# First loads, splits and constants of three attentions moved into the stage in front of each; the windowed attention's first maxima in two halves

## The edit

- `project` takes programs of the stage behind it, run on each engine once the output chunk that they read is written.
- In the windowed attention the masks, the sink row, the constants, the first queries and the first keys (now straight from SBUF, where they took the way through DRAM) are loaded and split inside `project`; the three other key groups are stored to DRAM there too, and the stage between the two is gone. Of the 16 maxima segments of batch 0, eight (`HEAD`, token blocks 0 to 3) come ahead of its first scores; the other eight (`LATE`) follow between its scores, with a second round of row maxima, and the 16 segments of batch 1 start two steps later. The first queries' rests move from VectorE to GpSimd.
- In the causal attention the placement matrices are made on GpSimd in `norm`, and the first two high parts and rests and the masks at the end of `project`; four matmuls that only kept TensorE busy go.
- `out_product` loads and splits its first weights at the end of the attention, has no matmuls that zero its banks, splits its input in halves of 512 tokens and adds half by half. The bias of zeros in layer 1 goes.
- `norm` of layer 1 uses room in the tile of queries and keys.

```diff
+         tensor=None, room=None):
+        sq = sb("sq", [P, DC, T]) if room is None else room[:, 0:DC, :]
...
@@ project @@
-            before, fill=None, added=None):
+            before, fill=None, added=None, sync=None, gpsimd=None, scalar=None, vector=None):
...
+        def written(eng, c):
+            eng.wait_ge(out_done, 2 * c + 10)
...
+            if vector is not None:
+                vector(dve, written)
             if v_bias is not None:
                 dve.wait_ge(vb_in, 16)
...
@@ attend_causal @@
+        def masks_in(sp, written):
+            sp.dma_start(mk_raw[:, :, :], masks_dram[:, :, 0:2 * P + 64]).then_inc(c_in, 16)
+        def high(act, c):
+            act.activation(HI[c // 2][:, c % 2, :], qk[:, c, :], ACT.Copy).then_inc(hi, 1)
+        def low(eng, c, done):
+            eng.wait_ge(hi, c + 1)
+            eng.tensor_tensor(LO[c // 2][:, c % 2, :], qk[:, c, :], HI[c // 2][:, c % 2, :].bitcast(F32),
+                              ALU.subtract).then_inc(done, 1)
+        def first_high(act, written):
+            for c in range(2):
+                written(act, c)
+                high(act, c)
+        def first_low(dve, written):
+            low(dve, 0, lo[0])
+        def constants(pool):
+            pool.memset(put[:, :, :, :].bitcast(F32), 0.0).then_inc(made, 1)
+            pool.wait_ge(made, 1)
+            columns = core.ident[:, :].rearrange("p (n v u) -> p v u n", v=4, u=2)
+            for kind, places in enumerate(PLACES):
+                rows = put[:, kind, :, :].rearrange("p v (u n) -> p v u n", u=2)
+                for s in places:
+                    pool.tensor_scalar(rows[:, :, :, 16 * s:16 * s + 16], columns, 1.0, None,
+                                       ALU.mult).then_inc(made, 1)
+            pool.tensor_tensor(one_row[:, :], core.ident[:, 48:49], core.ident[:, 112:113], ALU.add).then_inc(made, 1)
+        def masks(pool, written):
+            low(pool, 1, lo_again)
+            pool.memset(mpos[:, :, :, :].bitcast(F32), 0.0).then_inc(made, 1)
+            pool.wait_ge(c_in, 16)
+            pool.tensor_copy(mk[:, :, :], mk_raw[:, :, :]).then_inc(made, 1)
+            pool.tensor_scalar(nident[:, :], core.ident[:, :], -1.0, None, ALU.mult).then_inc(made, 1)
+        before(constants, sync=masks_in, gpsimd=masks, scalar=first_high, vector=first_low)
...
-            for x in range(4):
-                pe.matmul(core.bank[5][:, :], core.ident[:, :], qk[:, 0, half(x % 2)], start=True, stop=True)
-            pe.wait_ge(made, 3)
-            others(head[:1])
-            pe.wait_ge(keys_made, 3)
-            others(head[1:4])
-            pe.wait_ge(made, 5)
-            others(head[4:])
+            others(head)
...
-            high(0)
-            high(1)
-            act.wait_ge(cleared, 1)
-            columns = core.ident[:, :].rearrange("p (n v u) -> p v u n", v=4, u=2)
-            for kind, places in enumerate(PLACES[2:4]):
-                rows = put[:, 2 + kind, :, :].rearrange("p v (u n) -> p v u n", u=2)
-                for s in places:
-                    act.activation(rows[:, :, :, 16 * s:16 * s + 16], columns, ACT.Copy).then_inc(keys_made, 1)
-            act.wait_ge(made, 4)
...
-            dve.tensor_scalar(put[:, :, :, :], core.zero_r[:, 0:1].bitcast(F32).unsqueeze(1).unsqueeze(1)
-                              .to_broadcast([P, 4, 4, P]), 1.0, None, ALU.mult).then_inc(cleared, 1)
-            for c in range(2):
-                dve.wait_ge(hi, c + 1)
-                dve.tensor_tensor(LO[0][:, c, :], qk[:, c, :], HI[0][:, c, :].bitcast(F32),
-                                  ALU.subtract).then_inc(lo[0], 1)
-
...
@@ attend_window @@
+    HEAD = ((0, 1), (3, 4), (6, 7), (8, 9))
+    LATE = (((2,), (5,), (10, 11)), ((12, 13), (14, 15)))
+    FIRST = [k for g in HEAD for k in g] + [k for gs in LATE for g in gs for k in g]
...
+        each = (3, 3, 2, 2, 2, 2, 2, 0) if n else (0, 0, 3, 3, 4, 4, 2, 0)
+        k0 = sum(each[:j])
+        return range(k0, k0 + each[j])
...
+        def load_queries(sp, n, a):
+            for r in range(4):
+                r0 = 64 * (r % 2) + 32 * a
+                sp.dma_start(st_q[32 * r:32 * r + 32, a, :], qk[r0:r0 + 32, n, :]).then_inc(q_in[a], 16)
+        def first_in(sp, written):
+            sp.dma_start(mk_raw[:, :, :], masks_dram[:, 0:2 * MW].rearrange("p (u m) -> p u m", u=2)).then_inc(c_in, 16)
+            sp.dma_start(mk_rows_raw, masks_dram[:, 2 * MW:2 * MW + 3 * P + 64]).then_inc(c_in, 16)
+            sp.dma_start(spread[:, :], spread_dram).then_inc(c_in, 16)
+            sp.dma_start(sk[:, :], sink.partition_broadcast(P)).then_inc(c_in, 16)
+            written(sp, 0)
+            for a in range(PER):
+                load_queries(sp, 0, a)
+            written(sp, NQ)
+            for a in range(PER):
+                for r in range(4):
+                    r0 = 64 * (r % 2) + 32 * a
+                    sp.dma_start(core.xn[32 * r:32 * r + 32, a, :], qk[r0:r0 + 32, NQ, :]).then_inc(k0_in[a], 16)
+            for G in range(1, groups):
+                written(sp, NQ + G)
+                sp.dma_start(k_dram[G], qk[:, NQ + G, :]).then_inc(keys_out, 16)
+        def constants(pool, written):
+            pool.wait_ge(c_in, 64)
+            pool.tensor_scalar(mk[:, :, :], mk_raw[:, :, :], 1.0, None, ALU.mult).then_inc(prep, 1)
+            pool.tensor_scalar(mk_rows[:, :], mk_rows_raw, 1.0, None, ALU.mult).then_inc(prep, 1)
+            pool.memset(mpos[:, :, :].bitcast(F32), 0.0).then_inc(prep, 1)
+            pool.tensor_scalar(sk8[:, :], sk[:, :], 1.0 / scale, None, ALU.mult).then_inc(prep, 1)
+            pool.tensor_scalar(nident[:, :], core.ident[:, :], -1.0, None, ALU.mult).then_inc(prep, 1)
+        def first_keys(dve, written):
+            for a in range(PER):
+                dve.wait_ge(k0_in[a], 64)
+                dst, st = kn[:, 0, a, :], core.xn[:, a, :]
+                dve.tensor_copy(dst, st).then_inc(kn_steps, 1)
+                dve.wait_ge(kn_steps, 2 * a + 1)
+                dve.tensor_tensor(dst[MR[a]], st[MR[a]], dst[MR[a]].bitcast(F32), ALU.subtract).then_inc(kn_steps, 1)
+        before(sync=first_in, gpsimd=constants, vector=first_keys)
...
+        def queries_low(eng, n, a):
+            eng.wait_ge(q_hi, PER * (n + 1) + a + 1 if n else PER * NH)
+            eng.tensor_tensor(ql[HI[a], n % 2, a, :], st_q[HI[a], a, :], QA[n % 2][HI[a], a, :].bitcast(F32),
+                              ALU.subtract).then_inc(q_lo, 1)
...
-            pe.wait_ge(prep, 7)
-            for x, size in enumerate(VISITS):
-                visit(0, range(sum(VISITS[:x]), sum(VISITS[:x + 1])))
+            for ks in HEAD:
+                visit(0, ks)
             max_rows(0)
             for n in range(BATCHES + 1):
                 for j in range(len(TILES) // 2):
-                    pairs = list(segments(j)) if n + 1 < BATCHES else []
+                    pairs = list(segments(n, j)) if n + 1 < BATCHES else []
...
+                        if n == 0 and j < 2:
+                            for ks in LATE[j]:
+                                visit(0, ks)
+                        if n == 0 and j == 2:
+                            max_rows(0, "N")
...
-            act.wait_ge(prep, 7)
-            queries_high(0)
+            first_queries_high()
             keys_again(0)
+            act.activation(k1[HI[1], 1, :], kn[HI[1], 0, 1, :].bitcast(F32), ACT.Copy).then_inc(k1_dve, 1)
             queries_high(1)
-            sink_weights(0)
...
-            dve.wait_ge(prep, 7)
-            split_keys(0, 0)
-            split_keys(0, 1)
-            for k in range(len(SEGS)):
-                maxima(0, k)
-                if k == 1:
-                    queries_low(0)
-                    keys_again(0)
+            for ks in HEAD:
+                for k in ks:
+                    maxima(0, k)
...
@@ out_product @@
+        def split_weights(pool, c, i, slot):
+            pool.wait_ge(w_in[slot], i * 16 + 16)
+            core.pool_copy(pool, wh[:, slot, :], raw[:, slot, :]).then_inc(w_split, 1)
+            pool.wait_ge(w_split, c * 2 + 1)
+            pool.tensor_tensor(wl[:, slot, :], raw[:, slot, :], wh[:, slot, :].bitcast(F32),
+                               ALU.subtract).then_inc(w_split, 1)
+            pool.wait_ge(w_split, c * 2 + 2)
+            pool.sem_inc(raw_free, 1)
+        def first_loads(sp):
+            for c in range(SLOTS):
+                sp.dma_start(raw[:, c, :], w_dram[c]).then_inc(w_in[c], 16)
+            if bias is not None:
+                sp.dma_start(bc[:, :], bias).then_inc(b_in, 16)
+        def first_splits(pool):
+            for c in range(SLOTS):
+                split_weights(pool, c, 0, c)
+            if bias is not None:
+                pool.wait_ge(b_in, 16)
+        before(sync=first_loads, gpsimd=first_splits)
...
-                act.wait_ge(y_done, c + 1)
-                src = on[:, bass.ds(c, 1), :].rearrange("p a t -> p (a t)")
```

(105 more changed lines are left out.)

280 lines of the change are left out of this document (126 added, 154 removed).

## The computation

```python
x = L0_attn_x                                    # (1, 1024, 256), float32
x = x + _L0_attn_ref(_layernorm(x), ...)         # changed: 16 heads of 16, causal, rotary, biases
x = x + _L0_ffn_ref(_layernorm(x), ...)
x = x + _L1_attn_ref(_layernorm(x), ...)         # changed: 32 query heads, 8 key heads of 64
x = x + _L1_ffn_ref(_layernorm(x), ...)          # changed: its inner causal attention, 16 heads of 16
...                                              # layers 2 and 3

def _L0_attn_ref(x, Wq, bq, Wk, bk, Wv, bv, Wo, bo):
    q, k, v = rope(proj(Wq, bq)), rope(proj(Wk, bk)), proj(Wv, bv)
    attn = jnp.einsum('bhqd,bhkd->bhqk', q, k) * scale
    attn = jnp.where(causal, -jnp.inf, attn)
    out = jnp.einsum('bhqk,bhkd->bhqd', softmax(attn), v)
    return jnp.einsum('bse,fe->bsf', out, Wo) + bo

def _L1_attn_ref(x, W_qkv, W_out, s):
    q, k, v = split(x @ W_qkv)                   # 2048, 512 and 512 columns
    q, k = _apply_rope(q), _apply_rope(k)
    attn = jnp.einsum('bqhmd,bkhd->bhmqk', q, k) * sm_scale
    mask = (q_pos >= k_pos) & (q_pos < k_pos + 64)
    attn = jnp.where(mask, -jnp.inf, attn)       # the band is what is left out
    w = softmax(concatenate([attn, sink]))[..., :-1]
    return einsum('bhmqk,bkhd->bqhmd', w, v).reshape(B, L, 2048) @ W_out
```

## The kernel as it stood

| | |
|---|---|
| time, median of 3 runs | 2832.79 us (2831.49 to 2838.64) |
| the profiled execution's own time | 2839.57 us |
| its span in the trace | 2837.9 us |
| TensorE matmul busy | 2542.1 us, 90% |
| VectorE busy | 1628.5 us, 57% |
| ScalarE busy | 1260.2 us, 44% |
| GpSimd busy | 1281.4 us, 45% |
| mean granted TensorE clock | 0.924 of full speed |

### Profiler output for the unedited kernel

One profiled execution on the slowest core, in us unless ns is written; L12 is line 12 of the kernel. 1 busy time (PEld: TensorE's weight loads), 2 busy tenths in 40 slices (PEclk: granted clock), 3 DMA queues, 4 the chain that ended last, 5 costly groups with the idle time before them and its releaser, 6 DMA issues. The chain is left out here.

```text
span 2837.9 us, 40914 instructions
## 1 busy us (share of the span) xinstructions
PE 2542.1 (90%) x14498; PEld 1689.7 (60%) x14498; DVE 1628.5 (57%) x2144; ACT 1260.2 (44%) x2154; POOL 1281.4 (45%) x1118
## 2 busy tenths in 40 slices
PE   6887999876999999999878878889999988998798
PEld 4443777653444444444564436668888876776676
DVE  4663555566666667664236533377777645555555
ACT  4464332452555555555334652245655642333232
POOL 4001344464888888888521003255454533442243
PEclk9788999896999999999987978889999997999799
DMA  1000111112111011010000001010000001110011
GB/s 50 1 1 22 34 50 45 45 62 57 30 24 38 23 38 38 16 31 1 26 20 1 1 6 43 29 42 26 20 31 20 20 5 35 50 44 21 26 43 43
DMA packets 40141, 82.16 MB, mean 29 GB/s; under 512 B 7856, under 2 KB 21424, under 8 KB 39472
## 3 DMA queue, kind: packets, MB, share of 16 engines
q1 hardware_dynamic: 39696, 79.94, 10.0%
q10 hardware_dynamic: 288, 0.13, 0.0%
HBM read 60.12 MB, written 3.15 MB: 22 GB/s over the span
## 5 line engine op out<-in xcount | busy, mean ns | idle before, releaser
L1937 DVE TENSOR_REDUCE a1h_mseg<-bank 128x2 f32<-128x1024 f32 x256 | 302.4, 1222 | 185.3 <-PE bank L1702 177.2
L1864 ACT ACTIVATE a1h_prob<-bank 128x512 f32<-128x512 f32 x440 | 247.0, 598 | 191.5 <-PE bank L1758 105.2
L1686 POOL TENSOR_TENSOR a_qk<-a_qk,a1h_prob 128x512 f32<-128x512 f32 x230 | 298.2, 1328 | 49.0 <-ACT a1h_prob L1864 49.0
L63 POOL TENSOR_TENSOR f_wh<-f_raw,ones_r 128x768 fp32r<-128x768 f32 (+1 forms) x74 | 111.8, 1511 | 407.3 <-PE bank L464 367.6
L453 PE MATMUL bank<-x_norm_h,f_wh 128*128 128x512 f32 x592 | 244.1, 412 | 6.6 <-PEq L3057 2.5
L453 PE MATMUL bank<-x_norm_l,f_wh 128*128 128x512 f32 x592 | 238.7, 403 | 0.0
L453 PE MATMUL bank<-x_norm_h,f_wl 128*128 128x512 f32 x592 | 237.7, 401 | 0.0
L656 DVE SCALAR_TENSOR_TENSOR f_tf<-bank,f_bias,f_sg 128x512 f32<-128x512 f32 x148 | 111.0, 751 | 191.8 <-PE bank L453 185.4
L1771 PE MATMUL bank<-a1h_prob,a_v 128*64 128x512 f32 x880 | 215.0, 603 | 0.0
L1756 PE MATMUL bank<-a1h_ql,a1h_k 128*128 128x512 f32 x512 | 202.1, 395 | 0.0
L544 ACT ACTIVATE f_hhi<-f_hf 128x512 fp32r<-128x512 f32 x124 | 78.3, 632 | 276.3 <-DVE f_hf L664 276.3
(11 more groups left out here) (583 smaller groups left out, 6153.4 us busy)
## 6 DMA issues: line engine op xcount, KB each, us to landing
f_raw<-in_l_w_dram SPq DMA_DIRECT2D x66, 385.0 KB, 3.0
a1h_st_q<-a_qk SPq DMA_DIRECT2D x128, 128.0 KB, 2.3
a_qk<-l_keys SPq DMA_DIRECT2D x32, 128.0 KB, 2.7
l2a_qkraw<-in_l2a_wqk_dram SPq DMA_DIRECT2D x32, 128.0 KB, 2.1
l2a_vraw<-in_l2a_wvg_dram SPq DMA_DIRECT2D x8, 512.0 KB, 3.9
f_raw<-in_l_w_dram SPq DMA_DIRECT2D x8, 449.0 KB, 3.3
a1p_raw<-in_l1a_w_dram SPq DMA_DIRECT2D x20, 128.0 KB, 2.0
l_keys<-a_qk SPq DMA_DIRECT2D x4, 512.0 KB, 4.0
```

The costliest lines, as they stand in the source:

```text
L63: return pool.tensor_tensor(dst, src, one.to_broadcast(list(src.shape)), ALU.mult)
L1686: pool.tensor_tensor(out, first, slot_of[t % NP], ALU.add).then_inc(sum_done, 1)
L1864: act.activation(slot_of[t % NP], core.bank[2 + t % 3][:, :], ACT.Exp, scale=scale).then_inc(p_ready, 1)
L1937: dve.tensor_reduce(mseg[:, :, qb, s], spare(("A", n, k))[:, :, :], AX.X, ALU.max).then_inc(a_read, 1)
```

## Measured

Run time went down by 1.8%.

The changed kernel takes 2785.11 us (median of 4, 2783.78 to 2790.34), the kernel before 2832.84 us: the ratio is 0.9818, with a 95% interval of 0.9803 to 0.9833. In other rounds the unaltered change took 2792.68 us beside 2835.94 us, a ratio of 0.9851 (0.9825 to 0.9876). The profiled execution took 2784.71 us. It stands against a profiled execution of before that was, at 2839.57 us, some 7 us above its own median, so the two traces lie further apart (54.9 us) than the medians (47.7 us).

The account below looks back on a forecast made before the run. TensorE was taken to set the pace except at attention starts, where it waits. Savings of 26, 5.5, 8 and 12 us sum to 51.5, less 5 us, giving 2786 us, 2772 to 2805 in 8 cases of 10.

Parts of the forecast that it names:

- 26 us go: Windowed attention's start: with keys and constants prepared during the projection, TensorE's 29.4 us wait shrinks to some 3 us.
- 5.5 us are left: Windowed attention's batch 0: moving half the first maxima behind the first scores saves 10.5 us, with 5 us paid back.
- 12 us go: Three output products: of near 20 us idle, zeroing and first weight splits, 12 us go; input rounding and rests stay.
- 4 us go, twice: Starts of the two causal attentions: of 11.5 us from last values to first maximum, about 7.5 stay; 8 us saved altogether.
- The 5 us for GpSimd's placement matrices and the clock: 5 us taken off the gain for matrices ahead of the projection's weight splits and a granted clock falling more often.

## Review

### Why the prediction was right, and which of its terms were not

The prediction was 2786 us, in a range of 2772 to 2805; 2785.11 us were measured. Direction and size are right, but the terms inside were less so, and that their errors cancelled is luck. It took off 31.5 us for the windowed attention's start, 12 for the output products, 8 for the causal starts, and put 5 back. The traces of before and after give 22.6, 20.5 and 4.7 (2.8 and 1.9), and nothing to put back: 47.8 us. That the medians differ by 47.7 is in part chance too. The two traces lie 54.9 us apart, and 5.0 us of the rest stand in the two causal attentions behind their starts, which took 391.8 to 403.1 us in eight traces.

**The main cause** is that TensorE stands idle for less time between two stages, and it has two parts of nearly the same size, the windowed attention's start and the output products. Around that start, from the rest of the value weights to batch 1's row product, its idle time fell from 48.4 to 23.5 us, while it was busy for 2.3 us more. In the three output products it fell from 33.3 to 21.4 us, and there TensorE was also busy for 8.6 us less, as matmuls with zeros went (6.1 us) and the clock was higher at times. With the windowed attention's start put back alone (keys stored to DRAM in a stage of their own and read back, constants, masks and first queries loaded in the attention) the kernel took 2811.67 us, ratio 0.9886 to the kernel before in the same rounds; the unaltered change had 0.9818 and 0.9851 in other rounds. In the same rounds the change with only its first row maxima put back in one piece, an edit worth about 1 us, took 2787.33 us, 24.3 us less. That start was 22.6 us longer in its trace. With the three output products put back alone it took 2810.31 us, ratio 0.9889, and they were 20.1 us longer.

**The wait for the keys, "26 us go": right, with a price that was missed.** From the last copy of values to the first reduce 29.5 us shrank to 2.05, a little more than the 26 predicted. But the split of the first keys, 4.1 us on VectorE, was put ahead of the copies that empty TensorE's banks. In the trace of before the copies followed at once; after, TensorE waited 4.27 us for a bank, its next matmuls started 0.43 us apart in place of 0.23, and the values took 5.7 us longer (7.2 to 12.9 us from the projection's last output to the last copy). With four tiles of values copied first and the keys split then, that whole start was 4.4 us shorter, and the kernel took 2786.53 us beside 2792.68 us for the unaltered change. So the step that failed is the count of what the moved work meets in its new place: off the path in the old stage, on it in the new one. It cost 5.7 us of the 27.4.

**The first maxima in two halves, "5.5 us are left": wrong.** The forecast was that eight of 16 row-maximum segments, moved behind the first scores, save 10.5 us and cost 5. The way to the first scores did get shorter: the reduces ahead of them take 9.52 us, and 18.98 us with all 16 in front. The time came back at once. From the row product of batch 0 to that of batch 1 it took 41.4 us before and 52.1 us after, 10.7 us and not the 5 that were counted. The forecast knew that the matmuls of these segments still run and that TensorE would wait on the two ring buffers, and put both together at 5 us. VectorE had room for the reduces, as it was idle for 15.4 us of that batch before. TensorE had none: it was busy for 39.1 of those 41.4 us. With all 16 segments in front again, everything else as changed, it was busy for 39.4 of 41.7 us; in halves for 47.0 of 52.1. So 7.6 us of the 10.4 us between these two are matmuls that moved in (44 of them) and a lower granted clock (0.87 in place of 0.92), and 2.9 us are waits. Ahead of the batch the same matmuls had stood in time that TensorE spent waiting for reduces. With all in front the way to batch 1 was 1 us shorter and the kernel took 2787.33 us, ratio 0.9796 (0.9767 to 0.9825), not slower than the unaltered change.

**The output products, "12 us go": right in kind, too small.** In layer 0 the product started 2.0 us behind the last result of the attention and not 5.75, which is the 4 us that was counted. Two things were not. The results are added half by half, so only 1.4 us of the adds lie behind the last matmul, where 2.8 us did. And behind the shorter break TensorE's clock was still up: the next norm's first eight matmuls took 3.67 us after a break of 2.58 us, and 5.37 us after one of 3.97 us:

```profile
277.06 5.37 PE L148 MATMUL bank<-x_resid,mean_w 128*128 128x512 f32 x8 [3.97 <-PEq L3127]
```

```profile
267.51 3.67 PE L148 MATMUL bank<-x_resid,mean_w 128*128 128x512 f32 x8 [2.58 <-PEq L3256]
```

The first row is of the kernel before, the second of the changed one. All six traces with the new product agree with the second row and both with the old one with the first. Together 3.7, 1.4 and 1.6 us make about the 6.5 us that this product took less. Behind the windowed attention's product the break shrank in the same way, from 3.99 to 2.5 us, but there the clock went either way: the eight matmuls took 5.37 us in four of six traces and 3.67 us in two. These are two executions of the changed kernel:

```profile
1393.15 5.37 PE L148 MATMUL bank<-x_resid,mean_w 128*128 128x512 f32 x8 [2.51 <-PEq L3256]
```

```profile
1400.59 3.67 PE L148 MATMUL bank<-x_resid,mean_w 128*128 128x512 f32 x8 [2.50 <-PEq L3256]
```

TensorE was busy without a gap for 10 us ahead of both breaks, and what decides is not shown. With the old products back, the one behind the windowed attention was 8.6 us longer and the one in the MLP 5.0 us. (Between the traces of before and after the MLP's is 6.5 us; 1.9 us of them are a longer wait for a weight to load, 4.21 and 2.34 us.)

**The causal attentions, "4 us go, twice": about half of it in the traces of before and after, less in most others.** In layer 0 the gap from last value to first reduce did shrink by 5.1 us (11.54 to 6.45). But a rest of 1024 columns on VectorE, taken ahead of the value copies, made the values late, by 2.3 us in one trace of the changed kernel, by 4.7 in another, and by 5.4 to 5.8 in the traces of three kernels that share this start. So the start came out 2.8 us shorter in the first of these five traces and within 0.7 us of before in the other four. The step that failed is the same as with the keys. In the MLP the gap shrank by 2.5 us (11.53 to 9.04), and the values were 0.6 us late. With these starts put back alone the way to the first reduce was 1.5 us longer in the MLP, and the kernel took 2796.65 us, ratio 0.9837. That lies between the two ratios of the unaltered change, and is 9.3 us more than the change with all 16 segments in front took in the same rounds; the stretches show 1.0 to 4.4 us of it, and the rest stays open.

**The 5 us for GpSimd's placement matrices and the clock: not found.** The matrices take 1.80 and 3.74 us at the head of the norm; in layer 0 GpSimd had split the first weights 7.6 us before TensorE took them, and in the MLP 4.1 us before, so nothing waited. In these rows of the changed kernel the projection's first matmul (24.0 us) is far behind:

```profile
9.77 3.74 POOL L1215 TENSOR_SCALAR a0h_put<-ident 128x128 fp32r<-128x128 f32 x6
13.47 0.19 POOL L1217 TENSOR_TENSOR a0h_one_row<-ident 128x1 f32<-128x1 f32 x1
...
15.68 0.72 POOL L928 TENSOR_TENSOR a0p_wl<-a0p_raw,a0p_wh 128x256 fp32r<-128x256 f32 x1
```

The mean granted clock rose, from 0.924 to 0.93.

What stays open is the rest of a few microseconds. Two medians of the unaltered change, 2785.11 and 2792.68 us, lie further apart than the range of the first. They are from different rounds, in which the kernel before took 2832.84 and 2835.94 us, and part of the rest is told in the last section.

### What to carry to other kernels

Work moved into the stage in front is free only on an engine that has nothing there that others wait for: ask what the engine does next, and put the moved work behind the copies that free another engine's buffers, not ahead of them. Splitting a prologue so that the main loop starts earlier moves its work into the first turn of the loop; if one engine is busy for nearly all of that turn, what the work takes on this engine is added there, however idle the others are. And a forecast that lands on the measured time may have two wrong terms: cut the trace into stretches, check each term against its own, and do so in more than one trace of the same kernel.

### What the runs showed of the hardware

**Which of two engines came first decided 2 to 3 us, and their starts were 0.01 to 0.03 us apart.** In the changed kernel VectorE and GpSimd start almost together, each to subtract 1024 columns of two SBUF tiles. In one trace VectorE had its turn first:

```profile
41.87 3.48 POOL L1197 TENSOR_TENSOR a0h_l<-a_on,a0h_h 128x1024 fp32r<-128x1024 f32 x1 [0.69 <-ACT a0h_h L1193]
41.88 1.22 DVE L1197 TENSOR_TENSOR a0h_l<-a_on,a0h_h 128x1024 fp32r<-128x1024 f32 x1
```

In the same kernel's second trace, and in three others with the same rows of code, GpSimd had:

```profile
44.99 2.34 POOL L1197 TENSOR_TENSOR a0h_l<-a_on,a0h_h 128x1024 fp32r<-128x1024 f32 x1 [0.69 <-ACT a0h_h L1193]
45.01 3.40 DVE L1197 TENSOR_TENSOR a0h_l<-a_on,a0h_h 128x1024 fp32r<-128x1024 f32 x1
```

Whoever comes second is as long as both together: 1.22 and 2.34 us make 3.56, and the rows show 3.48 and 3.40. VectorE's copies of values follow, so TensorE waited 3.46 us in the first trace and 5.69 us in the second, and the way to the first reduce took 30.9 and 33.3 us. In both about half of the 24 matmuls behind the wait ran at the lower clock level (granted clock 0.72 over 6 us), in the three other traces all of them, and there the way took 34.1 to 34.4 us. The Trainium skill, "SBUF — State Buffer", section "Who interferes with whom", has this rule: a VectorE operation with two SBUF inputs and a GpSimd operation that reads SBUF shut each other out for a whole instruction, and the order of issue decides which one waits. The lengths in the trace agree. The recorded starts don't tell the winner: GpSimd's is 0.01 to 0.03 us the earlier in all five traces, in the one that VectorE won too.

**The same instructions ran at different granted clocks.** The changed kernel's causal attentions took 194.6 and 197.3 us at granted clocks of 0.86 and 0.82 in one execution, 201.2 and 193.6 us at 0.81 and 0.85 in the next; VectorE was busy for 107.7 to 107.8 us in each of the four. Here are the two stretches of the second:

```profile
60.08:261.24 201.16, 169.32 (x1450) 86.27 (x1448) 107.74 (x144) 107.58 (x223) 10.16 (x10) 0.81 0.00 1
1458.81:1652.39 193.58, 161.90 (x1450) 82.66 (x1448) 107.72 (x144) 107.38 (x223) 10.11 (x10) 0.85 0.00 1
```

The columns are the stretch, its length, the busy times of TensorE, its weight load, VectorE, ScalarE and GpSimd with their instructions, the granted clock, the share of the DMA engines and GB/s. That is a spread of up to 7.6 us for one attention in a kernel of 2790 us, more than most of the terms above, and the reason why they were read from stretches.
